# A sandwich of attention and mixture of experts on eight cores: GpSimd's requests within a routed tile in another order, and work at four stage borders moved

## What was changed

- Within a routed tile, GpSimd's requests go from W1, W2, rows, W3, both halves of the accumulation to W1, rows, W2, first half, W3, second half. Each half waits for both halves of the tile before.
- At the start the load of Wq waits for nine normalized tiles of x instead of three, that of Wk for thirteen; three small loads come two tiles later; one tile of transposes less is done ahead.
- The transposes of the first shared unit move into the last tiles of attention, and its first product waits for the normalization of all but the last tile.
- At the border to the routed tiles, the slot products come one part later, the lists are finished before the last multiplication of the last A unit, and the second matrix of that unit goes ahead of the first routed tile's transposes.
- In the B units the shared rows are asked for one unit earlier, and the last two residual sums go from GpSimd to VectorE.

```diff
@@ sync
-                if gti == 2:
+                if gti == 4:
                     q.dma_start(out=bqk[:], in_=bqkd).then_inc(d_small, 16)
...
-                while loaded < min(n + 4, NU):
+                while loaded < min(n + 5, NU):
...
                 for c in (2 * pair, 2 * pair + 1):
-                    q.wait_ge(g_o, c + 1)
+                    if c < NT - 2:
+                        q.wait_ge(g_o, c + 1)
+                    else:
+                        q.wait_ge(v_o, c - NT + 3)
@@ gpsimd
-            g.wait_ge(v_n1, 3)
+            g.wait_ge(v_n1, 9)
             g.dma_start(out=Wq_b, in_=Wq).then_inc(d_wq, 16)
+            g.wait_ge(v_n1, 13)
             g.dma_start(out=Wk_b, in_=Wk).then_inc(d_wk, 16)
...
-            def add_rows(i):
+            def add_rows(i, h):
 
                 n = NA + i
-                for h in range(2):
-                    if i >= 1:
-                        g.wait_ge(d_add[h], 16 * i)
-                    g.wait_ge(v_y, 2 * i + h + 1)
-                    g.wait_ge(s_y, 4 * NA + 2 * i + h + 1)
-                for h in range(2):
-                    g.indirect_dma_start(out=accd, out_offset=bass.IndirectOffsetOnAxis(ap=col(sidx, 2 * i + h), axis=0),
...
+                if i >= 1:
+                    g.wait_ge(d_add[0], 16 * i)
+                    g.wait_ge(d_add[1], 16 * i)
+                g.wait_ge(v_y, 2 * i + h + 1)
+                g.wait_ge(s_y, 4 * NA + 2 * i + h + 1)
+                g.indirect_dma_start(out=accd, out_offset=bass.IndirectOffsetOnAxis(ap=col(sidx, 2 * i + h), axis=0),
...
                     load_w(W1, wb1, i + 1, d_w1)
+                if i + 3 < RT:
+                    gather_x(n + 3)
                 if i >= 1:
                     g.wait_ge(t_y, 4 * n)
                     load_w(W2, wb2, i, d_w2)
-                if i + 3 < RT:
-                    gather_x(n + 3)
+                    add_rows(i - 1, 0)
                 if i + 1 < RT:
                     g.wait_ge(t_h3, 2 * (H0[n] + 1))
                     load_w(W3, wb3, i + 1, d_w3)
...
-                else:
-                    add_rows(i - 1)
-            add_rows(RT - 1)
+                if i >= 1:
+                    add_rows(i - 1, 1)
+            for h in range(2):
+                add_rows(RT - 1, h)
...
-            for c in range(NT):
+            for c in range(NT - 2):
                 add_x1(c)
@@ tensor
+                    if b == 1 and kb in (13, 14):
+                        unit_T(0, kb - 13)
...
-                if gti + 2 < TT:
-                    rows_T(gti + 2)
+                if gti + 1 < TT:
+                    rows_T(gti + 1)
...
                     elif first:
-                        t.wait_ge(s_t, NT)
+                        t.wait_ge(s_t, NT - 1)
...
-                pair = 4 * (n - 2) + part - 2
+                pair = 4 * (n - 2) + part - 3
...
-            unit_T(0, 0)
-            unit_T(0, 1)
             for n in range(NU):
+                if n == NA:
+                    down(n - 1)
+                    unit_T(n, 0)
+                    unit_T(n, 1)
...
-                if n == NA - 1:
-                    unit_T(n + 1, 0)
-                    unit_T(n + 1, 1)
@@ vector
+                if n == NA - 1:
+                    lists()
                 muls(n, 1)
...
-            lists()
...
+            for c in (NT - 2, NT - 1):
+                v.wait_ge(s_nrm, c + 1)
+                v.wait_ge(d_x1l[c % 8], 16 * (c // 8 + 1))
+                v.tensor_tensor(out=x1l[c % 8], in0=acc[c % 8], in1=x1l[c % 8], op=ALU.add).then_inc(v_o, 1)
```

More of the change, by code:

```diff
@@ L182, in build @@
         v_lmax, v_sm, v_ek, v_mm, v_p1, v_pos, v_I, v_idx = [sem("v_" + n) for n in ("lmax", "sm", "ek", "mm", "p1", "pos", "I", "idx")]
-        v_sidx, v_cw, v_mul, v_y, v_z, v_stc, v_mc = [sem("v_" + n) for n in ("sidx", "cw", "mul", "y", "z", "stc", "mc")]
+        v_sidx, v_cw, v_mul, v_y, v_z, v_stc, v_mc, v_o = [sem("v_" + n) for n in ("sidx", "cw", "mul", "y", "z", "stc", "mc", "o")]
         s_sd1, s_xnT, s_u, s_M, s_G, s_exp = [sem("s_" + n) for n in ("sd1", "xnT", "u", "M", "G", "exp")]
@@ L549, in _ @@
             assert next(pieces, None) is None
-            def add_rows(i):
+            def add_rows(i, h):
                 n = NA + i
-                for h in range(2):
-                    if i >= 1:
-                        g.wait_ge(d_add[h], 16 * i)
-                    g.wait_ge(v_y, 2 * i + h + 1)
-                    g.wait_ge(s_y, 4 * NA + 2 * i + h + 1)
-                for h in range(2):
-                    g.indirect_dma_start(out=accd, out_offset=bass.IndirectOffsetOnAxis(ap=col(sidx, 2 * i + h), axis=0),
-                                         in_=Y[(2 * n + h) % 4], in_offset=None, bounds_check=last_a, oob_is_err=True,
-                                         compute_op=ALU.add).then_inc(d_add[h], 16)
+                if i == 0 and h == 0:
+                    g.wait_ge(v_sidx, 1)
+                    g.wait_ge(d_zero, 16 * (NT + 2 - 2 * NA))
+                    for k in range(4):
+                        g.wait_ge(d_y[k], 16 * (2 * NA // 4 + (k < 2 * NA % 4)))
+                if i >= 1:
[4 more added lines that the diff above has]
+                g.indirect_dma_start(out=accd, out_offset=bass.IndirectOffsetOnAxis(ap=col(sidx, 2 * i + h), axis=0),
+                                     in_=Y[(2 * n + h) % 4], in_offset=None, bounds_check=last_a, oob_is_err=True,
+                                     compute_op=ALU.add).then_inc(d_add[h], 16)
             g.wait_ge(d_score, 32)
@@ L711, in gate_R, with unit_T @@
                 t.transpose(bank(6)[:, P:P + NEXP], lgT[0:NEXP, :], identf[0:NEXP, 0:NEXP]).then_inc(t_gr, 1)
+            def unit_T(n, q):
+                kind, i = UNITS[n]
+                xg_landed(t, n)
+                if n == 0 and q == 0:
+                    t.wait_ge(s_xnT, NT)
+                if 2 * n + q >= 1:
+                    t.wait_ge(s_xT, 2 * n + q)
+                for a in range(DS):
+                    ins = t.transpose(bankb(7)[:, a * P:(a + 1) * P], Xg[n % 3][:, q * 2 * ROW + a * P:q * 2 * ROW + (a + 1) * P], identb[:])
+                ins.then_inc(t_x, 1)
             def attend_all(b):
@@ L727, in _ @@
             rows_T(0)
-            rows_T(1)
             for gti in range(TT):
-                if gti + 2 < TT:
-                    rows_T(gti + 2)
+                if gti + 1 < TT:
+                    rows_T(gti + 1)
                 values(gti)
@@ L781, in _ @@
             attend_all(1)
[L783 to L792, removed]
             def hidden(n, hf, first):
@@ L837, in down @@
                         else:
-                            t.wait_ge(v_idx, 1)
+                            t.wait_ge(v_sidx, 1)
                         for a in range(na):
@@ L873, in _ @@
                     gate_mm(29)
-                if n >= 1:
+                if n >= 1 and n != NA:
                     down(n - 1)
@@ L964, in take_logits, with take_XT @@
                     s.copy(lgT[0:NEXP, :], bank(6)[0:NEXP, 0:P]).then_inc(s_lgT, 1)
+            def take_XT(n, q):
+                s.wait_ge(t_x, 2 * n + q + 1)
+                if n >= 2:
+                    s.wait_ge(t_h3, 2 * (H0[n - 2] + HALVES[n - 2]))
+                s.copy(blocks(XT[n % 2], DS)[:, :, q * P:(q + 1) * P], blocks(bankb(7), DS)).then_inc(s_xT, 1)
             def normalize(b, kb):
@@ L980, in normalize @@
                     take_xfT(i - 2)
+                if b == 1 and kb in (13, 14):
+                    take_XT(0, kb - 13)
                 sd(4 + kb % 2, (v_stb, i + 1), s_sdb)
@@ L1018, in _ @@
                 normalize(1, kb)
[L1020 to L1024, removed]
             def silus(n, hf):
@@ L1059, in combined @@
                                          scale=rstd(6 + c % 4)).then_inc(s_nrm, 1)
-            take_XT(0, 0)
-            take_XT(0, 1)
             for n in range(NU):
+                if n == NA:
+                    take_y(n - 1)
+                    take_XT(n, 0)
+                    take_XT(n, 1)
                 if n + 1 < NU and n != NA - 1:
@@ L1069, in _ @@
                     take_logits(28, 29)
-                if 1 <= n <= FIRST_B:
+                if 1 <= n <= FIRST_B and n != NA:
                     take_y(n - 1)
@@ L1084, in _ @@
                         s.activation(Sc[:, 256:512], Sc[:, 256:512], AF.Exp).then_inc(s_lexp, 1)
-                if n == NA - 1:
-                    take_XT(n + 1, 0)
-                    take_XT(n + 1, 1)
                 combined(n, 2)
```

## The program it belongs to

```python
# x: (16, 2048, 1024); D = 1024, 16 experts of inner width 512, shared expert of 1024
q = xn @ Wq.T + bq; k = xn @ Wk.T + bk; v = xn @ Wv.T + bv        # xn = layernorm(x)
weights = softmax(q @ k.T / 32, axis=-1)
x = x + layernorm(einsum('bqk,bqd->bkd', weights, v))
# experts, on xt = layernorm(x)
scores = softmax(xt @ gate_w.T)          # best 2 of 4 groups, then best 4 experts of them
y = sum over a token's 4 experts e of c[t, e] * ((silu(xt @ w1[e]) * (xt @ w3[e])) @ w2[e])
z = (silu(xt @ ws1) * (xt @ ws3)) @ ws2
x = x + layernorm(y + z)
```

## Baseline

| | |
|---|---|
| median of 3 runs | 2492.86 us (2487.63 to 2493.73) |
| the profiled execution | 2479.41 us |
| its span, slowest core (core 1) | 2477.9 us |
| spans of the eight cores | 2396.3 to 2477.9 us |
| TensorE busy, share of the span | 2168.8 us, 88% |
| first product of the first shared unit starts | 907.34 us |
| first product of the first routed tile starts | 1121.08 us |
| first product of the first B unit starts | 2272.62 us |

### Its profile

The page is one execution under the profiler, slowest core; times in us unless marked ns, Lnnn a source line. Parts: engine busy times, 40 slices in busy tenths (PEclk is TensorE's granted clock), DMA queues, the critical chain, the costliest instruction groups (busy, mean ns, idle before and its releaser), DMA issues.

```text
span 2477.9 us, 41947 instructions; the slowest of 8 cores (2396.3 to 2477.9 us)
## 1 busy us (share of the span) xinstructions
PE 2168.8 (88%) x14866; PEld 1404.2 (57%) x14866; DVE 897.2 (36%) x2098; ACT 822.2 (33%) x1150; POOL 795.8 (32%) x693
## 2 busy tenths in 40 slices
PE   3999989999998987978888888888888878889986
PEld 1444445544444555756666666666666656567764
DVE  3622467732445427641222222122221221123543
ACT  1233234413233432213332333333333323334553
POOL 0000001100001100014655555556555655552433
PEclk9999999999999989999999999999999999999998
DMA  8273469963646887319887788888767777776884
GB/s 174 74 212 69 77 164 211 202 112 77 102 88 182 184 153 130 78 55 239 162 171 179 160 170 178 179 166 171 164 129 156 125 154 159 107 126 156 266 263 175
DMA packets 119643, 377.76 MB, mean 152 GB/s; under 512 B 42896, under 2 KB 43024, under 8 KB 110608
## 3 DMA queue, kind: packets, MB, share of 16 engines
q0 software_dynamic: 73120, 238.93, 52.7%
q1 hardware_dynamic: 46320, 136.15, 16.7%
HBM read 493.15 MB, written 193.20 MB: 277 GB/s over the span
## 4 chain that ended last, share of the span: by engine, by line
PE 53%; DMA 23%; issue 8%; DVE 7%; POOL 4%; ACT 2%; another core or an unknown queue 1%; SPq 1%; POOLq 0%; DVEq 0%; ACTq 0%
PE PS L818 19%; PE PS L840 9%; DMA RA<-wb,XNB 9%; PE PS L667 9%; PE PS L650 4%; PE PS L633 4%; DMA out<-RG 4%; DMA RG<-x 3%; DMA x1d<-RG 3%; POOL accd L559 2%; DMA RA<-x 2%; PE PS L684 2%; PE PS L791 2%; PE PS L755 1%
## 5 line engine op out<-in xcount | busy, mean ns | idle before, releaser
L818 PE MATMUL PS<-XS,RA 128*128 128x256 bf16 x5056 | 624.1, 284 | 118.6 <-DMA RA<-wb,XNB 80.3
L818 PEld LDWEIGHTS PS<-XS,RA 128*128 128x128 bf16 x5056 | 507.2, 102 | 204.3 <-issue 128.6
L1024 ACT COPY XS<-PS 128x1024 bf16<-128x1024 bf16 x190 | 192.2, 1012 | 561.2 <-remote 299.9
L532 POOL DMA_INDIRECT RA<-wb,XNB x237 | 244.8, 1033 | 396.4 <-PE PS L818 140.7
L1361 DVE TENSOR_SCALAR RA<-PS,RV 128x512 f32<-128x512 f32 x158 | 118.6, 751 | 585.8 <-PE PS L840 475.8
L840 PE MATMUL PS<-RA 128*128 128x512 bf16 x1264 | 294.9, 382 | 25.8 <-ACT RA L1045 16.4
L1351 DVE TENSOR_TENSOR RA<-RA,PS 128x512 bf16<-128x512 f32 x222 | 151.5, 687 | 420.4 <-PE PS L818 286.5
L559 POOL DMA_INDIRECT accd<-RA,XNB x158 | 252.9, 1601 | 54.8 <-issue 41.0
L818 PE MATMUL PS<-XS,RX 128*128 128x256 bf16 x2048 | 237.6, 278 | 1.3 <-DVE RA L1351 1.3
L684 PE MATMUL PS<-RV,RA 128*128 128x512 bf16 x1024 | 226.2, 380 | 0.0
L667 PE MATMUL PS<-RX,RG 128*128 128x512 bf16 x1024 | 221.3, 380 | 2.1 <-ACT RG L937 2.1
(11 more groups left out here) (177 smaller groups left out, 1962.4 us busy)
## 6 DMA issues: line engine op xcount, KB each, us to landing
wb<-w POOLq DMA_DIRECT2D x48, 1024.0 KB, 10.5
RG<-x SPq DMA_DIRECT2D x32, 512.0 KB, 7.1
x1d<-RG SPq DMA_DIRECT2D x32, 512.0 KB, 6.9
RG<-x1d SPq DMA_DIRECT2D x32, 512.0 KB, 5.0
RV<-accd SPq DMA_DIRECT2D x32, 512.0 KB, 6.8
out<-RG SPq DMA_DIRECT2D x32, 512.0 KB, 5.3
accd<-XNB SPq DMA_DIRECT2D x20, 512.0 KB, 7.0
RA<-x SPq DMA_DIRECT2D x16, 512.0 KB, 5.2
```

Source lines behind the costliest of these rows:

```text
L532: g.indirect_dma_start(out=dst, out_offset=None, in_=src, in_offset=bass.IndirectOffsetOnAxis(ap=col(widx, i), axis=0), bounds_check=last_ ...
L818: ins = t.matmul(bank((0 if first else 2) + j)[:, (gp % 2) * 256:(gp % 2 + 1) * 256], W[:, c0:c0 + P], XT[n % 2][:, a * 256:(a + 1) * 256] ...
L1024: s.copy(blocks(XT[n % 2], DS)[:, :, q * P:(q + 1) * P], blocks(bankb(7), DS)).then_inc(s_xT, 1)
```

## Timing with the edit

The kernel now needs 5.0% less time.

| | before | after |
|---|---|---|
| first comparison, median | 2493.3 us (4 runs) | 2370.72 us (4 runs) |
| its ratio | | 0.9495 (0.9437 to 0.9554) |
| second comparison (a later run of the whole change), median | 2445.32 us (7 runs) | 2368.62 us (4 runs) |
| its ratio | | 0.9641 (0.9528 to 0.9753) |

A forecast was written before the change was run, and what follows sets the result against it. TensorE was taken to bound the kernel, waiting for transfers where the change acts. 43 us from weight waits and 43 at the borders sum to 86, plus 7 for the clock: 2400 us, 2340 to 2455 eight times in ten.

The forecast's parts named there:

- The mechanism: Routed tiles: weight requests come late behind the accumulation in the same queue; TensorE's waits for expert weights are 80.3 us.
- the 27 waits: Routed stage: TensorE's 80.3 us of waits for expert weights came in 27 pieces, more than the changes of W1.
- The step that failed: Routed tiles: two thirds of 80.3 us of weight waits go, some 53, with 10 given back at W3: 43 us.
- the halves as the cure and the rows as a bystander: Routed tiles: one half between W3 and W1, the other between W2 and W3; GpSimd reaches W1 one issue earlier.
- The clock: Whole kernel: less idle time should raise TensorE's granted clock a little, for which 7 us were added.
- The borders: Moves outside the routed tiles' request order: 43 us in all, some of which VectorE's lists may absorb.
- about 18 at the start: Start: x no longer shares the DMA with Wq and Wk; about 18 of 45.9 us idle go.
- 6 for the transposes in attention: Attention: the transposes moved there save some 6 of 9.8 us.
- 9.5 at the entry to the routed tiles: Entry to routed tiles: the matrix moved ahead of the first routed transposes saves most of 9.5 us.
- 8 for earlier rows: B units: shared rows asked for earlier save 8 of 12.3 us.
- 2 at the tail: Tail of the kernel: 2 us saved.
- The rival's loop: Routed tiles: landing, first half, W3, second half loop in 12 us or more, 1 us longer per tile; about 2529 us; slower 0.08.

## Afterwards

### Why the prediction was right, and where it was not

The measured time was 2371 us against 2400 predicted. The forecast gain of 93 us lies between the 123 us of one comparison and the 77 us of a second one of the same two kernels. On the slowest core, which is what is timed, the main cause is the new order of GpSimd's requests in the routed tiles: alone it gave a ratio of 0.9775, the moves at the borders alone 0.9885, both together 0.9641 to 0.9495. On cores 4 to 7 of the runs of each part, which were the faster ones there, the two weighed the same: 36 us by the order alone, 37 by the borders alone.

**The mechanism was right.** The prediction said that TensorE waits for weights because the accumulation stands ahead of them in the one queue. With the accumulation's requests kept but emptied, the idle time before the first product fell from 97 to 10 us, the routed stage from 1050 to 917 us, while GpSimd was busy for as long as before (cores 0 to 3 of that run against cores 4 to 7 of before). That their place in the queue counts, and not only their bytes, is shown by the run in which the second half of the accumulation was asked for behind W3 and the first ahead of it: with the same bytes the wait before the first product fell from 97.0 to 41.9 us. The Trainium skill says on its page "DMA: Bandwidth & Descriptors", in the section "Two DMAs through the same engine are not ordered", that descriptors of one queue on one engine start in order; the trace agrees: a request for W1 landed after 6.7 to 6.9 us behind the accumulation and after 2.2 to 2.8 us without it. One reading on the way did not follow: the 27 waits that the prediction compared with the changes of W1 stand on a line that serves W1 and W3. Split by product it holds all the same, as on that core the first product alone waited more than 1 us in 32 of 79 tiles.

How the order works is seen in GpSimd's own timeline. Before, one tile of core 5 (start, duration, engine, line, what it asks for; in brackets the idle time before it): W1, W2, rows twice, W3, both halves, next W1.

```profile
1241.03 1.07 POOL L532 DMA_INDIRECT RA<-wb,XNB  x1 [0.27 <-issue]
1243.46 1.04 POOL L532 DMA_INDIRECT RA<-wb,XNB  x1 [1.37 <-PE PS L791]
1244.78 1.01 POOL L542 DMA_INDIRECT RT<-xn2d,XNB  x1 [0.27 <-issue]
1246.05 1.00 POOL L542 DMA_INDIRECT RT<-xn2d,XNB  x1 [0.27 <-issue]
1247.36 0.99 POOL L532 DMA_INDIRECT RA<-wb,XNB  x1 [0.30 <-issue]
1249.09 1.64 POOL L559 DMA_INDIRECT accd<-RA,XNB  x1 [0.74 <-issue]
1251.00 1.59 POOL L559 DMA_INDIRECT accd<-RA,XNB  x1 [0.27 <-issue]
1253.20 1.06 POOL L532 DMA_INDIRECT RA<-wb,XNB  x1 [0.61 <-issue]
```

After, one tile of core 5: W1, rows twice, W2, a half, W3, the other half, next W1.

```profile
1256.39 1.03 POOL L536 DMA_INDIRECT RA<-wb,XNB  x1 [1.03 <-PE PS L824]
1257.69 1.00 POOL L546 DMA_INDIRECT RT<-xn2d,XNB  x1 [0.27 <-issue]
1258.97 1.00 POOL L546 DMA_INDIRECT RT<-xn2d,XNB  x1 [0.27 <-issue]
1260.24 1.00 POOL L536 DMA_INDIRECT RA<-wb,XNB  x1 [0.27 <-issue]
1262.12 1.61 POOL L567 DMA_INDIRECT accd<-RA,XNB  x1 [0.89 <-DMA accd<-RA,XNB]
1264.01 1.03 POOL L536 DMA_INDIRECT RA<-wb,XNB  x1 [0.27 <-issue]
1265.31 1.59 POOL L567 DMA_INDIRECT accd<-RA,XNB  x1 [0.27 <-issue]
1268.98 1.03 POOL L536 DMA_INDIRECT RA<-wb,XNB  x1 [2.08 <-PE PS L824]
```

Before, the last two requests ahead of the next W1 are 256 rows of accumulation. After, the rows fill the time between W1 and W2, in which GpSimd waited for TensorE, and one half stands ahead of W3 instead of two ahead of W1.

**The step that failed: where the wait comes back.** The prediction took 53 us off the waits for weights and gave 10 back at W3. With the new order alone the wait before the first product fell by 69 us (97.0 to 27.7), and W3 took back 10 (8.0 to 18.3), as foretold; but the second matrix took back 35 (5.0 to 39.6), a term that the sum left out. Moving the rows ahead puts them in front of W2: with that move alone the second matrix waited 45.3 us instead of 5.0, and the kernel was not faster (1.0013, 0.9951 to 1.0075). With the halves apart alone the same happened at W3, 55.7 us instead of 8.0, and the gain could not be told from none (0.9952, 0.989 to 1.0014). Only the two together lowered the sum of the three waits clearly, from 110 to 86 us; so the prediction's picture of the halves as the cure and the rows as a bystander was wrong, too. Idle time fell by a net 24 us, and with the whole change by 16 (110 to 94), not 43.

**The clock was undersized.** 7 us were allowed for it. TensorE's own work in the routed stage of core 5 took 945.33 us before and 919.73 with the new order alone, at a granted clock of 0.96 and 0.99: 26 us for the same multiplications. With the whole change it was 932.6 us with the moved 6.9 counted in, 13 us less, at 0.97. Two first products of the kernel before, on core 1, show how: 32 multiplications right after a wait of 5.21 us, and 32 without one:

```profile
1517.09 6.16 PE L818 MATMUL PS<-XS,RA 128*128 128x256 bf16 x32 [5.21 <-DMA RA<-wb,XNB]
...
1526.99 3.66 PE L818 MATMUL PS<-XS,RA 128*128 128x256 bf16 x32
```

The granted clock was 0.58 of full speed over the first of these stretches, so most of it ran at the lower of the two levels (1.2 GHz), and 1.00 (2.4 GHz) over the second. So this wait cost its 5.21 us and 2.5 us more behind it. The Trainium skill's page "TensorE: Matmul & The Clock Gate", "Part 1: The HAM clock gate", says that activity is what lifts the throttle; the trace agrees, with 6.16 us right after idle time against 3.66 in running work.

**The borders came as summed.** 43 us were predicted: about 18 at the start, 6 for the transposes in attention, 9.5 at the entry to the routed tiles, 8 for earlier rows, 2 at the tail. On cores 4 to 7 they gave 15.1, 9.9, 8.6, 7.0 and 1.7 us, 42 in all. The start is the least sure of these: in runs with the old borders it took 112.3 to 113.2 us, not the 116.6 of the first trace, so some 12 us may be nearer.

**The rival's loop exists, and cost little.** The strongest way to a slower kernel was that the first half must wait for the second half of the tile before. GpSimd did wait: 61.0 us on core 5 in the routed stage after the change, 7.5 before. But a tile took 12.6 us from W1 to W1 instead of 13.2 (middle 60 tiles of core 5), not 1 us more: most of these waits fell into time that GpSimd had to spare. What they can delay is W3, whose wait grew by the 10 us above; how much of that is theirs is not shown.

**The total fits by parts that don't.** On cores 4 to 7 of the two first traces the change gave 65 us, 42 at the borders and 24 in the routed tiles, where the prediction had 43 and, with the clock, 50. So the routed tiles gave half of what was forecast for them, and that the time still came out 29 us below the forecast is luck: in the first comparison the slowest cores, which are timed, gained more, for a reason that the prediction does not name. In the first trace of before, cores 0 and 1 needed 1101 and 1121 us for the routed tiles where cores 4 to 7 needed 1046 to 1056 (on core 1 the first product of the first B unit starts at 2241.92 us; the 2272.62 us given with the profile before is in the second B unit). TensorE stood idle there for 34 and 39 us inside its products, and on cores 4 to 7 not at all; core 1 is the one that the prediction was read from. What stopped it, and why the gap between the cores was smaller in other runs, was not settled by these runs.

### What to carry to other kernels

When several kinds of request share one queue, ask for each of them what stands ahead of it and how long its consumer can wait; moving one request can just move the wait to the next in line, as it did here, so look for the order that spreads the bytes over all the gaps. Try parts of such a reordering together before dropping one: here neither part alone gave a gain in time that could be told from none. Split a wait by which transfer ends it, since one line of code can stand for two of them.

### What the runs showed of the hardware that was not expected

- A request that moves nothing (all indices out of bounds) waits in the queue like one that does: with 79 tiles and at most 16 changes of expert, the first product waited more than 1 us in 32 to 36 tiles before (cores 4, 5 and 7), so at least half of these waits were for requests that moved nothing.
- The accumulation into DRAM is the queue's heaviest user: emptying it took the bytes of the routed stage's software queue from 170.84 to 90.07 MB, by less than half, but the DMA share from 0.85 to 0.37 (core 5 of before, core 0 of the run with the accumulation emptied).
- With hardly any idle time left TensorE ran at a granted clock of 1.00, and its routed work took 904.5 us instead of 945.3 at 0.96 (the same two cores).
